# First attention of a two-layer network: straight slots of four heads, operands packed by DMA, rotary and splits on Pool

## The edit

The loop becomes straight code over steps (batch, group, head) for batches -2 to 8. In step (b, j, k) PE runs the scores of head k of group j of batch b, values of the group before, and one item of preparing batch b+2 or finishing batch b-1 through PSUM bank 7; each item first waits until the bank's last reader is done (`claim`). DVE normalises q and k; rotary and the split in three parts move to Pool; the parts go by DMA to a DRAM scratch and come back as 72-row operands, 18 transfers for each group of four heads, into a ring of three groups. The 128 identity multiplications per batch and their copies from PSUM go, the copies that repeat parts go, the memsets of QT and KT go, and in the quantisation one reciprocal becomes an integer subtraction. Fill: the first two batches are prepared before the first scores. The diff, cut to its core and with less indentation:

```diff
+RING0 = 3
+KEYS = NT * (NT + 1) // 2 * P
...
-SP = sb("SP", [P, 2, NT, H, 3, HD], BF16, ctx)
-QT = sb("QT", [P, H, T], BF16, ctx)
-KT = sb("KT", [P, H, T], BF16, ctx)
-V1 = sb("V1", [P, NT, NV0, PAD], F32, ctx)
...
+QT = sb("QT", [P, RING0, GH, T], BF16, ctx)
+KT = sb("KT", [P, RING0, GH, T], BF16, ctx)
+QP = sb("QP0", [P, 3, T], BF16, ctx)
+KP = sb("KP0", [P, 3, T], BF16, ctx)
+QR = sb("QR0", [P, T], F32, ctx)
+KR = sb("KR0", [P, T], F32, ctx)
+V1 = sb("V1", [P, 4, NT, NV0, PAD], F32, ctx)
+PT = sb("PT", [P, 2, GH, KEYS], F32, ctx)
...
-        pool.memset(QT[:, :, :], 0.0).then_inc(s_mem, 1)
-        pool.memset(KT[:, :, :], 0.0).then_inc(s_mem, 1)
-        pool.memset(V1[:, :, :, :], 0.0).then_inc(s_mem, 1)
...
-    link(e.reciprocal(bb, a))
+    yield lambda: e.tensor_scalar(bb.bitcast(I32), a.bitcast(I32), -1.0, float(0x7F000000), ALU.mult, ALU.add)
...
-def attention():
...
+    GROUPS = B * NG
+    PACK = 16 * 18
+    scale = float(HD) ** -0.5
+    rows = lambda g: slice(PAD * g, PAD * g + PAD)
+    cols_ = lambda t: slice(t * P, t * P + P)
+    at_, q0_ = (0, T, 2 * T, T + 3 * P), (0, P, 2 * P, 3 * P)
+    steps = [(b, j, k) for b in range(-2, B + 1) for j in range(NG) for k in range(GH)]
+    QKV = {(0, 2): 0, (0, 3): 1, (1, 0): 2, (1, 2): 3}
+    def in_prep(b):
+        return 0 <= b + 2 < B
+    def done(b):
+        return 1 <= b <= B
+    @block.sync
+    def _(sp):
+        def written(b):
+            sp.wait_ge(s_rq, 3 * (b + 1))
+            for c in range(3):
+                sp.dma_start(scratch[b % 2, 0, c], QP[:, c, :]).then_inc(s_wq, 16)
+            sp.wait_ge(s_rk, 3 * (b + 1))
+            for c in range(3):
+                sp.dma_start(scratch[b % 2, 1, c], KP[:, c, :]).then_inc(s_wk, 16)
+        def packed(s):
+            b, j = s // NG, s % NG
+            if s >= RING0:
+                sp.wait_ge(s_sc, GH * (s - RING0 + 1))
+            for op, to, ready in ((0, QT, s_wq), (1, KT, s_wk)):
+                if j == 0:
+                    sp.wait_ge(ready, 48 * (b + 1))
+                for r in range(3):
+                    for c in range(3):
+                        at = HD * (3 * r + c)
+                        src = scratch[b % 2, op, c if op == 0 else (r + c) % 3, j * GH * HD:(j + 1) * GH * HD]
+                        sp.dma_start(to[at:at + HD, s % RING0, :, :],
+                                     src.rearrange("(h e) t -> e h t", e=HD)).then_inc(s_pk[s % RING0], 16)
+        written(0)
+        packed(0)
+        packed(1)
+        written(1)
+        for t in range(GROUPS):
+            if t + 2 < GROUPS:
+                packed(t + 2)
+            if t % NG == 3 and t // NG + 2 < B:
+                written(t // NG + 2)
+    @block.tensor
+    def _(pe):
+        held = [(s_vz, 2)]
+        def claim(sem_, count):
+            pe.wait_ge(*held[0])
+            held[0] = (sem_, count)
+        for b, j, k in steps:
+            t, n = NG * b + j, b + 2
+            if 0 <= t < GROUPS:
+                h = GH * t + k
+                if k == 0:
+                    pe.wait_ge(s_pk[t % RING0], PACK * (t // RING0 + 1))
+                if h >= 2:
+                    pe.wait_ge(s_ex, h - 1)
+                for jt in range(NT):
+                    m = T - jt * P
+                    o = PS[:, 3 * (h % 2) + (0, 1, 2, 1)[jt], (0, 0, 0, 3 * P)[jt]:]
+                    pe.matmul(o[:, 0:m], KT[0:KS, t % RING0, k, cols_(jt)], QT[0:KS, t % RING0, k, jt * P:T], start=True, stop=False)
+                    ins = pe.matmul(o[:, 0:P], identb[:, :], trib[:, :], start=False, stop=True)
+                ins.then_inc(s_sc, 1)
+            if k and 0 <= t - 1 < GROUPS:
+                s = t - 1
+                if k == 1:
+                    pe.wait_ge(s_ex, GH * (s + 1))
+                    pe.wait_ge(s_qe, 2 * NT * (s // NG + 1))
+                    if s:
+                        pe.wait_ge(s_oe, s)
+                for jt in (k - 1,) if k < 3 else (2, 3):
+                    for g in range(GH):
+                        ins = pe.matmul(PS[rows(g), 6, q0_[jt]:T], V1[:, (s // NG) % 4, jt, (GH * s + g) % NV0, :],
+                                        PT[:, s % 2, g, at_[jt]:at_[jt] + T - q0_[jt]],
+                                        start=(jt == 0), stop=(jt == NT - 1), skip_group_check=True)
+                    ins.then_inc(s_pv, 1)
+            if in_prep(b) and (j, k) == (0, 0):
+                claim(s_xe, n + 1)
+                for i in range(NT):
+                    ins = pe.transpose(PS[:, 7, cols_(i)], XL[:, n, 1 + i, :], ident)
                 ins.then_inc(s_xt, 1)
+            if k == 1 and 0 <= t - 2 < GROUPS:
+                pe.wait_ge(s_oe, t - 1)
+                claim(s_yn, t - 1)
+                for i in range(NT):
+                    ins = pe.transpose(PS[:, 7, cols_(i)], OT[:, cols_(i)], ident)
+                ins.then_inc(s_og, 1)
+            if in_prep(b) and (j, k) in QKV:
+                i = QKV[j, k]
+                claim(s_qe, 2 * (NT * n + i + 1))
+                pe.wait_ge(s_xe, n + 1)
+                pe.matmul(PS[:, 7, 0:3 * D], xT[:, cols_(i)], W0[:, :], start=True, stop=True).then_inc(s_qk, 1)
...
+            if in_prep(b) and (j, k) in ((3, 0), (3, 2)):
+                a = k // 2
+                pe.wait_ge(s_ro, 2 * n + a + 1)
+                claim(s_fe, 2 * n + a + 1)
+                for i in range(NT):
+                    ins = pe.transpose(PS[:, 7, cols_(i)], qk[:, i, a * D:(a + 1) * D], ident)
+                ins.then_inc(s_ft, 1)
+    @block.scalar
+    def _(act):
...
+            if 0 <= t < GROUPS:
+                h = GH * t + k
+                act.wait_ge(s_sc, h + 1)
+                if t >= 2 and k == 0:
+                    act.wait_ge(s_pv, NT * (t - 1))
+                act.activation(PT[:, t % 2, k, :], PS[:, 3 * (h % 2):3 * (h % 2) + 3, :].rearrange("p k n -> p (k n)")[:, 0:KEYS],
+                               ACT.Exp, scale=scale).then_inc(s_ex, 1)
...
+            if in_prep(b) and (j, k) == (1, 3):
+                act.wait_ge(s_qe, 2 * NT * (n + 1))
+                if n:
+                    act.wait_ge(s_ro, 2 * n)
+                act.activation(sq[:, :, :], qk[:, :, :], ACT.Square).then_inc(s_sq, 1)
...
+    @block.vector
+    def _(dve):
...
+        def normal(n):
+            dve.wait_ge(s_sq, n + 1)
+            dve.tensor_reduce(rms[:, 0, :, :], sq[:, :, :].rearrange("p t (h e) -> p t h e", e=HD), AX.X, ALU.add).then_inc(s_rd, 1)
+            dve.wait_ge(s_rd, n + 1)
+            link(dve.tensor_scalar(rms[:, 0, :, :], rms[:, 0, :, :], 1.0 / HD, float(np.finfo(np.float32).eps), ALU.mult, ALU.add))
+            rsqrt(link, rms[:, 1, :, :], rms[:, 0, :, :], rms[:, 2, :, :])
+            q4 = qk[:, :, :].rearrange("p t (h e) -> p t h e", e=HD)
+            dve.tensor_tensor(q4, q4, rms[:, 1, :, :].unsqueeze(3).to_broadcast([P, NT, 2 * H, HD]), ALU.mult).then_inc(s_qn, 1)
...
+        for b, j, k in steps:
+            t, n = NG * b + j, b + 2
+            if j == 0 and k == 0 and 0 <= b < B:
+                work = quantised(b)
+            if k == 1 and 0 <= t - 2 < GROUPS:
+                outputs(t - 2)
+            if in_prep(b) and (j, k) in QKV:
+                i = QKV[j, k]
+                dve.wait_ge(s_qk, NT * n + i + 1)
+                if n >= 4:
+                    dve.wait_ge(s_pv, NT * NG * (n - 3))
+                if n and i == 0:
+                    dve.wait_ge(s_ft, 2 * n)
+                dve.tensor_copy(V1[:, n % 4, i, :, 0:HV0], PS[:, 7, 2 * D:3 * D].rearrange("p (h e) -> p h e", e=HV0)).then_inc(s_qe, 1)
+                dve.tensor_copy(qk[:, i, :], PS[:, 7, 0:2 * D]).then_inc(s_qe, 1)
+            if in_prep(b) and (j, k) == (1, 3):
+                normal(n)
...
+            if in_prep(b) and (j, k) in ((3, 0), (3, 2)):
+                a = k // 2
+                dve.wait_ge(s_ft, 2 * n + a + 1)
+                if n:
+                    dve.wait_ge((s_rq, s_rk)[a], 3 * n)
+                dve.tensor_copy((QR, KR)[a][:, :], PS[:, 7, :]).then_inc(s_fe, 1)
+            if 0 <= b < B:
+                next(work, None)
+                if j == 3 and k == 3:
+                    for _ in work:
+                        pass
+    @block.gpsimd
+    def _(pool):
...
+        def rotated(n, a):
+            pool.wait_ge(s_qn, n + 1)
+            q4 = qk[:, :, a * D:(a + 1) * D].rearrange("p t (h e) -> p t h e", e=HD)
+            a4 = sq[:, :, a * D:(a + 1) * D].rearrange("p t (h e) -> p t h e", e=HD)
+            rot = CT[:, C_ROT:C_XP].rearrange("p (a t e) -> p a t e", a=2, t=NT)
+            half = HD // 2
+            wide = lambda z, e: z.unsqueeze(2).to_broadcast([P, NT, H, e])
+            link(pool.tensor_tensor(a4[:, :, :, 0:half], q4[:, :, :, half:HD], wide(rot[:, 1, :, 0:half], half), ALU.mult))
+            link(pool.tensor_tensor(a4[:, :, :, half:HD], q4[:, :, :, 0:half], wide(rot[:, 1, :, half:HD], half), ALU.mult))
```

(200 more changed lines are left out.)

214 lines of the change are left out of this document (removed).

## What the kernel has to compute

```python
q = (x @ Wq.T).reshape(B, T, 2, nh // 2, hd)
k = (x @ Wk.T).reshape(B, T, 2, nh // 2, hd)
v = (x @ Wv.T).reshape(B, T, nh // 2, 2 * hd)
q, k = (_rms_norm(q), _rms_norm(k))
q, k = (_apply_rotary(q, cos, sin), _apply_rotary(k, cos, sin))
y1 = _causal_attn(q[:, :, 0], k[:, :, 0], v, scale)
y2 = _causal_attn(q[:, :, 1], k[:, :, 1], v, scale)
y = (y1 - lambda_full * y2).reshape(B, T, D)
attn = y @ Wproj.T
xd = (xq * xs[..., None]).reshape(x2.shape)   # 6-bit grid times block scale
ffn = xd @ wd.T + bias
```

## Where the time went without the edit

| what | value |
|---|---|
| median of 3 runs | 4967.42 us (4942.85 to 4968.43) |
| profiled execution, its own time | 4949.05 us |
| its span in the trace | 4947.5 us |
| PE busy | 4255.5 us (86%) |
| DVE busy | 3442.8 us (70%) |
| ACT busy | 2462.5 us (50%) |
| POOL busy | 2452.5 us (50%) |
| mean granted TensorE clock | 0.948 of full |

### One profiled run, no edit

One profiled execution on the slowest core, in us unless ns is written; L12 is line 12 of the kernel. 1 busy time (PEld: TensorE's weight loads), 2 busy tenths in 40 slices (PEclk: granted clock), 3 DMA queues, 4 the chain that ended last, 5 costly groups with the idle time before them and its releaser, 6 DMA issues. The chain is left out here.

```text
span 4947.5 us, 166394 instructions
## 1 busy us (share of the span) xinstructions
PE 4255.5 (86%) x69381; PEld 2717.4 (55%) x69381; DVE 3442.8 (70%) x5603; ACT 2462.5 (50%) x3332; POOL 2452.5 (50%) x3491
## 2 busy tenths in 40 slices
PE   3565647888799988999889998899988999899997
PEld 2333322222266665666656666566655666566665
DVE  6646466666477776777767776677766777677775
ACT  3343435777555544555445554455544555445553
POOL 1000021111277763777547774577736777267771
PEclk9787868999899999999999999999999999999999
DMA  1000001111122221222212231222212232123320
GB/s 30 0 0 0 0 1 62 47 43 49 45 75 77 76 60 49 76 76 76 63 44 77 77 78 49 57 77 77 77 38 63 77 78 73 34 77 78 78 73 19
DMA packets 186818, 273.11 MB, mean 55 GB/s; under 512 B 38864, under 2 KB 80848, under 8 KB 185424
## 3 DMA queue, kind: packets, MB, share of 16 engines
q1 hardware_dynamic: 186192, 263.28, 20.1%
HBM read 39.25 MB, written 8.39 MB: 10 GB/s over the span
## 5 line engine op out<-in xcount | busy, mean ns | idle before, releaser
L1355 ACT ACTIVATE ls_r<-PS 128x1024 f32<-128x1024 f32 x192 | 196.5, 1023 | 870.1 <-PE PS L1211 870.1
L1476 DVE TENSOR_TENSOR ls_a<-PS,TC 128x1024 f32<-128x1024 f32 x384 | 467.5, 1219 | 106.1 <-ACT ls_r L1355 105.2
L1486 DVE TENSOR_REDUCE ls_ss<-ls_r 128x16 f32<-128x1024 f32 x384 | 466.2, 1214 | 84.7 <-ACT ls_r L1389 84.7
L1114 POOL TENSOR_TENSOR ls_a<-ls_a,ls_q 128x1024 f32<-128x1024 f32 x192 | 452.5, 2357 | 97.5 <-DVE ls_q L1481 97.5
L1481 DVE TENSOR_TENSOR ls_q<-PS,TS 128x512 f32<-128x512 f32 x768 | 491.1, 681 | 0.0
L1134 POOL TENSOR_TENSOR ls_a<-ls_a,ls_q 128x1024 f32<-128x1024 f32 x192 | 456.5, 2378 | 0.0
L1287 PE MATMUL PS<-WO,ls_r 128*128 128x128 f32 x3072 | 402.2, 285 | 58.4 <-ACT ls_r L1392 58.4
L853 DVE TENSOR_REDUCE mxs<-PS 128x2 f32<-128x1024 f32 x256 | 309.1, 1221 | 177.7 <-PE PS L728 175.7
L1287 PEld LDWEIGHTS PS<-WO,ls_r 128*128 128x128 f32 x3072 | 365.3, 195 | 104.4 <-ACT ls_r L1392 104.4
L1211 PE MATMUL PS<-WQ,ls_xsT 128*128 128x512 f32 x768 | 386.6, 626 | 16.7 <-issue 11.9
L1219 PE MATMUL PS<-WQ,ls_xsT 128*128 128x512 f32 x768 | 371.7, 607 | 20.9 <-DVE ls_a L1476 20.9
(11 more groups left out here) (242 smaller groups left out, 8679.6 us busy)
## 6 DMA issues: line engine op xcount, KB each, us to landing
ls_vb<-ls_vt SPq DMA_DIRECT2D x1152, 130.0 KB
ls_vb<-ls_vt SPq DMA_DIRECT2D x672, 65.0 KB
ls_xs<-XL SPq DMA_DIRECT2D x42, 256.0 KB, 3.5
QT<-scratch SPq DMA_DIRECT2D x288, 32.0 KB
KT<-scratch SPq DMA_DIRECT2D x288, 32.0 KB
WQ<-wqkv SPq DMA_DIRECT2D x6, 1536.0 KB, 6.8
ls_vb<-ls_vz SPq DMA_DIRECT2D x96, 65.0 KB
scratch<-QP SPq DMA_DIRECT2D x24, 128.0 KB, 1.8
```

Of the source, the lines that this page charges most:

```text
L1114: pool.tensor_tensor(a4[:, 1], a4[:, 1], b4[:, 1], ALU.add).then_inc(s_ck, 1)
L1476: nc.vector.tensor_tensor(v4(A[fq])[:, a], src, tab, ALU.mult).then_inc(done, 1)
L1486: nc.vector.tensor_reduce(ss[:, fq, a * H:a * H + H], v4(SQ)[:, a], AX.X, ALU.add).then_inc(done, 1)
```

## A guess before measuring

The prediction took the first attention to be bound by its order, not one engine: eight batches 392 us, fill 58 and drain 12 give 462 against 635, about 173 gained on 4967; predicted 4795 us, range 4730 to 4870.

## Timing with the edit

Change in run time: -5.4%.

The changed kernel takes 4684.93 us (median of 4 runs, 4674.38 to 4689.24), the kernel before 4957.88 us (4 runs, 4942.85 to 4968.43). The ratio is 0.9455, interval 0.9434 to 0.9476: 273 us are gone, where 172 were forecast (from 4967 to 4795).

What follows compares the result with a forecast made beforehand.

Steps and rivals of the forecast that it cites:

- the stage was bound by its order and would be overlapped: First attention: each batch does 37.7 us of preparation, then 41.9 of attention; preparation of batch b+2 goes under attention of b.
- a batch should take the old attention stretch, 42 us: First attention, each batch after the change: the old attention's 42 us is the base to which preparation costs are added.
- the 49 of the forecast: First attention, time per overlapped batch: 42 us of attention, 5 on PE and a few for waits, about 49 us.
- 5 on PE plus a few for waits: Per batch: 5 us of PE transposes and projection, plus a few us waiting on the one bank and the preparation's round trip.
- the round trip that the forecast feared: Preparation in each batch: Square, normalise, rotary, transpose, met by PE in order; counted within the few us for waits.
- Fill 58, drain 12: Ends of the first attention: filling with two batches, whose chain stays serial, some 58 us; draining some 12.
- The base: Whole kernel before the change: 4967 us, which itself moved by 25; the gain of about 173 us was set against it.
- 392 were forecast: First attention, eight batches at about 49 us each: 392 us, before fill and drain.

## Looking back

### Why the forecast had the direction and missed the size

The main cause of the gain is the order. Of the 270.4 us by which the first attention, up to the start of the second, became shorter (682.6 to 412.2), 184.9 come back when the new work is run in serial order (597.1); the 85.5 left are what cheaper work gives even so, mostly a preparation of 28.5 us in place of 37.7 (eight times 9.2 is 74). That remainder comes by subtraction; its parts weren't run one by one. The split is rough: the serial order that was run is not the old one to the letter (a batch's end took 15.5 us in it, 11.8 before), and the granted clock over the stage was 0.76 in it, 0.80 before and 0.90 in the changed kernel. A further 8.75 us lie ahead of the stage.

- **That the stage was bound by its order and would be overlapped: right.** With the preparation alone taken out from under the attention the kernel took 4773.65 us, 89 more than the changed kernel; with the draining put back alone 4730.75; with both 4863.27.
- **The step that failed: "a batch should take the old attention stretch, 42 us".** That stretch was itself partly waiting. Before the change ACT's timeline shows a batch's last exponential ending at about 275.7, and after it only small copies, each waiting for PE:

```profile
275.69 0.59 ACT L468 ACTIVATE OT<-PS 128x512 f32<-128x512 f32 x1
279.35 0.60 ACT L468 ACTIVATE OT<-PS 128x512 f32<-128x512 f32 x1 [3.07 <-PE PS L416]
281.13 0.60 ACT L485 ACTIVATE xdT<-PS 128x512 f32<-128x512 f32 x1 [1.18 <-PE PS L438]
282.68 0.60 ACT L487 ACTIVATE YT<-PS 128x512 f32<-128x512 f32 x1 [0.96 <-PE PS L442]
287.78 0.60 ACT L456 ACTIVATE xT<-PS 128x512 f32<-128x512 f32 x1 [4.50 <-PE PS L375]
```

  From 275.7 to 287.5, 11.8 us, no exponential runs. Straight slots put this end under the next batch's scores. Without preparation a batch measured 29.5 us: 12.4 less than was taken over, in each of eight batches, 99 us in all. With the draining alone put back, a batch without preparation took 37.4 us, so the draining is 7.9 of the 12.4. It is less than the 11.8 of the old end, in which PE was busy for 7.1 us with work that is still to be done. The other 4.5 us stayed away with the draining back; what gave them was not isolated.

  With the draining put back, a batch with preparation took 47.75 us, near the 49 of the forecast: it had priced a kernel that overlaps preparation but drains each batch. That the two are so near is partly luck, as the stretch was 4.5 us shorter than the 42 taken over and the preparation on top of it cost 10.4 in place of 7.
- **"5 on PE plus a few for waits": 7 us forecast, about 11.5 measured** (41 less 29.5), and charged to eight batches where the last two prepare nothing. The largest piece is one stall, in all but the first of the six batches that carry a preparation. Before one exponential ACT stands idle for 8.66 us, before the same one of a batch without preparation (at 386.29) for 2.31: 6.35 of the 11.5. ACT's timeline, PE's waiting instruction and the list of waits in the changed kernel (who waited for whom: us in total, times, longest):

```profile
234.51 1.24 ACT L490 ACTIVATE PT<-PS 128x1280 f32<-128x1280 f32 x1 [0.47 <-PE PS L417]
244.41 1.24 ACT L490 ACTIVATE PT<-PS 128x1280 f32<-128x1280 f32 x1 [8.66 <-PE PS L417]
...
386.29 1.24 ACT L490 ACTIVATE PT<-PS 128x1280 f32<-128x1280 f32 x1 [2.31 <-PE PS L417]
```

```profile
239.12 0.77 PE L465 MATMUL PS<-WFT,xdT 128*128 128x128 f32 x2 [3.86 <-DVE Y L541]
```

```profile
PE PS L465 <- DVE Y L541: 19.3, 5, 3.9
```

  DVE normalises q and k in one piece at that point, so the division of a finished group comes late; PE's projection waits for the one PSUM bank that the division frees, and the scores behind it wait in PE's order. That wait is 3.86 us. Behind it PE's granted clock is 0.54 of full from 239.12 to 245.36, and the projection and the scores take 5.3 us to the next exponential, where they take 2.9 without preparation. Scores of 512 columns in the stall, and right behind it:

```profile
242.67 0.63 PE L416 MATMUL PS<-QT,KT 72*128 72x512 bf16 x1
...
246.60 0.38 PE L416 MATMUL PS<-QT,KT 72*128 72x512 bf16 x1
```

  Of the round trip that the forecast feared (Square, normalise, rotary, transpose), the first half is thus in this wait, by way of DVE's order: DVE waited up to 2.8 us for the Square and then normalised for 5.9 before it came to the division. For the rotary PE waited 0.5 us in all. This is read from the trace; moving the normalisation wasn't tried.
- **Fill 58, drain 12: nearly right.** The fill measured 56.6 us, and from the last exponential (394.04) to the last addition (409.16) the stage took 15.1.
- **The start was left out of the sum.** The first attention begins 8.75 us earlier. Taking the two memsets of QT and KT out of the old kernel moved that start by 8.15 us; the forecast put them at nothing, without a reason.
- **The base.** The forecast stood on 4967, the median beside the result is 4958: 9 of the 110 us between forecast and result.

In sum, eight batches took 295.7 us (98.33 to 394.04) where 392 were forecast, and these 96 us are most of the miss of 110.

### What to carry to other kernels

Before pricing an overlap, split the longer side too: look in each engine's timeline for the stretch behind its last large instruction. What ends there is a pipeline's drain, and straight code across iterations can hide it along with the preparation. Its gain is not its length, as its work stays: the end was 11.8 us long here, and putting the draining back cost 7 to 8 per batch. Take the floor of a pipelined batch from the busy time of its busiest engine at full clock (28.4 us of PE in 29.5 here), and not from the length of the stage.

### What was not expected of the hardware

**A Pool memset held a small VectorE instruction until it ended.** In the kernel before, Pool clears QT from 0.75 to 7.67 us and KT from 7.61 to 14.56:

```profile
0.75 6.92 POOL L243 MEMSET QT<- 128x8192 bf16 x1 [0.29 <-POOLq L1614]
7.61 6.95 POOL L244 MEMSET KT<- 128x8192 bf16 x1
```

In that time VectorE's first two TENSOR_SCALAR on 128x4 numbers, 0.17 us in the same kernel with the memsets taken out, took 3.20 and 5.53 us and ended at 7.69 and 14.58, with the memsets. TENSOR_REDUCE beside them kept its 0.69. Three memsets of 6.92 us, unchanged, still stand ahead of the second attention, and there three of these TENSOR_SCALAR took 5.03 to 5.62 us.

**VectorE was slower beside Pool's rotary.** Two steps of the quantisation, a TENSOR_TENSOR of two SBUF tiles and a TENSOR_SCALAR of one, both 128x512, in the lists of their lines after, and then before:

```profile
L293 DVE TENSOR_TENSOR qa<-qa,qc x9: 291/1586/1589, 34.5 to 382.8; 128x512 f32<-128x512 f32 x8, 128x128 f32<-128x128 f32 x1
...
L294 DVE TENSOR_SCALAR qa<-qa x9: 226/1487/1499, 34.8 to 386.9; 128x512 f32<-128x512 f32 x8, 128x128 f32<-128x128 f32 x1
```

```profile
L299 DVE TENSOR_TENSOR qa<-qa,qc x9: 291/691/692, 43.6 to 651.7; 128x512 f32<-128x512 f32 x8, 128x128 f32<-128x128 f32 x1
...
L300 DVE TENSOR_SCALAR qa<-qa x9: 227/427/428, 43.9 to 652.4; 128x512 f32<-128x512 f32 x8, 128x128 f32<-128x128 f32 x1
```

Their medians went from 0.691 to 1.586 us and from 0.427 to 1.487 where Pool's elementwise passes run; in the last batch, with Pool idle, the two took 0.69 and 0.42. Pool's own went from 1.26 at the least to a median of 1.59 in the rotary's last addition. The Trainium skill (GPSIMD Engine Reference, section 1, Specifications) says that GpSimd shares its SBUF interfaces with VectorE and contends with VectorE instructions in a two-port mode or with two SBUF inputs; the traces agree for the two inputs, and give the size; whether the TENSOR_SCALAR ran in such a mode they do not show. What it cost a batch was not isolated; DVE is busy for 28 us of 41.

**The clock moved with what stood ahead of the scores.** With preparation and draining both put back in serial order, the new preparation ran at a granted clock of 0.50 (the lower level, 1.2 GHz) and the attention behind it at 0.78, with PE busy for 36.47 us; before, with 128 more multiplications ahead of the scores, the two stretches had 0.68 and 0.96. Overlapped, the batch has 0.92 while it carries a preparation and 1.00 without one. So part of what the order is worth is clock. That the missing multiplications caused the 0.78 was not isolated, and alone they do not: with only the preparation taken out from under the attention they were missing too, and the two stretches had 0.70 and 1.00. Nor is a granted 1.00 always full speed: the fill's row shows 1.00, but a 512-column scores matmul at its end, at 96.60 us, took 0.63 us, as long as in the stall at the lower level, and 0.38 later.
